# An index limit on the indirect gathers of a graph network kernel

## The chip, the cores and the metric

The kernel runs on one core of one Trainium2 chip. The metric is the device time of one execution in microseconds (us); lower is better. Engines are named as in the profile: PE is the matrix engine (PEld its weight loads), DVE the vector engine, ACT the scalar engine, POOL the GpSimd engine, SP the engine that issues the plain transfers.

## The reference

A graph with 3125 nodes of 128 features and 100000 edges, sorted by destination, goes through four layers. Each ends in `x = layernorm(x + layer(x))`.

```
# layer 0, three relational convolutions in a row, with relu:
agg[n, r] = mean over edges e with dst[e]=n, type[e]=r of h[src[e]]     # r = 0..4
h = sum_r agg[:, r] @ W[r] + h @ root + b
# layer 1: attention over edges, weights exp(-leaky_relu(s1[src] + s2[dst])), then layernorm and elu
# layer 2:
agg[n] = sum over edges with dst[e]=n of edge_weight[e] * x[src[e]];  y = agg @ W.T + b
# layer 3: mean of the 128 edge attributes per destination node, joined to x, then a two-layer MLP
```

## The kernel before

Nodes are padded to 3200 (`TILES` = 25 tiles of 128). Edges stand in chunks of 128, one edge in each partition; `U` = 6 chunks make a group. Because edges are sorted by destination, a tile of destination nodes needs a contiguous run of groups; the kernel computes these runs itself, into `groups` (all tiles) and `rest` (all but tile 0, whose many edges are handled densely by counts).

Each convolution first multiplies the nodes by all five relation matrices and writes the products to a table in HBM, one row for each pair of node and relation: `y1_tab` (16000 rows of 256 floats), `y2_tab` and `y3_tab` (16000 rows of 128 floats). Layer 2 has `z_tab` (3200 rows of 128 floats). The rows of a chunk's source nodes are then gathered, and PE multiplies them by a one-hot matrix of the destinations that DVE makes, which sums them by node. There are four such passes, k = 0 to 3: over `y1_tab`, `y2_tab`, `y3_tab` and `z_tab`. Passes 0 to 2 go over `rest` (120 groups), pass 3 over `groups` (147 groups). In passes 1 and 2 PE also counts how often each source occurs (L1452), for the attention of layer 1, which runs between pass 2 and pass 3.

The work of a group goes round four engines:

- ACT copies the next chunk's column of row numbers into `idx_r[:, q]` (L570). It may do so when the last gather of slot q has landed (`s_msg[k][q]`), and it raises `s_idx[k]`.
- POOL issues one indirect DMA for each chunk (`gather`, L484 to L497): it takes 128 rows of the table by the numbers in `idx_r[:, q]` and puts them in `msg_r[:, q]`, a ring of six slots. Ahead of q = 0 and q = 3 it waits until PE has freed three slots (`s_free[k]`) and ACT has written three columns.
- DVE makes the one-hot matrices (`hot_r`, L983, L886, L890) and in passes 1 and 2 those of the sources (`shot_r`, L1007).
- PE waits for each slot's rows and multiplies (`chunk0` L1387, `chunk1` L1452 and L1474, `chunk2` L1452 and L1507, `chunk3` L1597 and L1598), and frees the slot. Between tiles it has other work: root terms, the dense part of tile 0 (L1414, L1420) and the next table (L1399).

The row numbers are `src * 5 + type` for passes 0 to 2 (`row_i`) and `src` for pass 3 (`src_i`). Padding edges have source 3199 and type 0.

Of the kernel before, what the change touches and what calls it, by code (L numbers as in the profile page):

```python
# [51 lines left out]
def build(nc, x_nodes, x_t, src_c, dst_c, typ_c, wgt_c, dst_rows, attr, node_type, emb, w1, root1, w2, root2,  # L52
          w3, b1r, b2r, emb_parts, gat_w, l2_w, m_w1, m_w2, rows, out):
    ctx = ExitStack()
    with ctx:
# [3 lines left out]
        def sem(name):  # L59
            return ctx.enter_context(nc.semaphore(name))  # L60
# [148 lines left out]
        s_msg = [[sem(f"s_msg{k}_{q}") for q in range(U)] for k in PASS]  # L209
# [28 lines left out]
        def tile_range(eng, what, D, of=groups):  # L238


            return eng.value_load(of[0:1, what, bass.ds(D, 1)])
# [201 lines left out]
        @block.gpsimd  # L443
        def _(pool):

            for s in (*(s for k in PASS for s in s_hot[k]),
                      s_y1_free, s_csum, s_einv_acc, *s_flush.values(), *s_y_free, *s_y_ev, *s_c_ev, *s_c_ev_act, *s_c_free, s_mmev):
                pool.sem_inc(s, 1)
            pool.sem_inc(s_vfree, VD)
            pool.sem_inc(s_wev, 2)  # L450
            pool.sem_inc(s_heavy_out, 32)
            pool.sem_inc(s_cfree, COUNT_SLOTS)
            pool.sem_inc(s_prob_free, 2 * PARTS)
            for k in PASS:
                pool.sem_inc(s_free[k], 2 * U)
                pool.sem_inc(s_idx[k], U)

            def iota_to(to, pattern, base=0, channel_multiplier=0):
                pool.iota(to, pattern=pattern, base=base, channel_multiplier=channel_multiplier,
                          allow_small_or_imprecise_dtypes=True).then_inc(s_const, 1)  # L460

            iota_to(tile_lo[:, :], [[P, TILES]])
            iota_to(tile_hi[:, :], [[P, TILES]], base=P - 1)
            iota_to(chunk_up[:, :], [[1, CPP]], base=1, channel_multiplier=CPP)
            iota_to(chunk_dn[:, :], [[-1, CPP]], base=CHUNKS, channel_multiplier=-CPP)
            pool.memset(ident[:, :], 0.0).then_inc(s_const, 1)
            pool.memset(before[:, :], 1.0).then_inc(s_const, 1)
            pool.wait_ge(s_const, 6)
            pool.affine_select(out=ident[:, :], in_=ident[:, :], compare_op=ALU.not_equal, fill=1.0, base=0,
                               pattern=[[-1, P]], channel_multiplier=1).then_inc(s_const, 1)  # L470
            pool.affine_select(out=before[:, :], in_=before[:, :], compare_op=ALU.is_gt, fill=0.0, base=0,
                               pattern=[[1, 32]], channel_multiplier=-1).then_inc(s_const, 1)
            iota_to(rel_iota[:, :], [[1, R]])
            iota_to(pcol[:, :], [[0, 1]], channel_multiplier=1)
            iota_to(iota[:, :], [[1, NP]])
            iota_to(iota_h[:, :], [[1, HALF]])
            pool.memset(ones[:, :], 1.0).then_inc(s_const, 1)
            pool.memset(zeros_b[:, :], 0.0).then_inc(s_const, 1)
            iota_to(wlo[:, :], [[D4, WN]])
            iota_to(whi[:, :], [[D4, WN]], base=D4 - 1)  # L480
            iota_to(wbase[:, :], [[KEYS, WN]])
            pool.memset(eps[:, :], EPS).then_inc(s_const, 1)

            def gather(k, table, width, of=rest):  # L484

                end = tile_range(pool, P1, TILES - 1, of)
                with pool.Fori(1, end) as p:
                    freed = pool.snap(p * U)
                    for q in range(U):
                        if q % UH == 0:  # L490
                            pool.wait_ge(s_free[k], freed + (q + UH))
                            pool.wait_ge(s_idx[k], freed + (q + UH))
                            pool.sem_inc(s_go, 1)
                        pool.indirect_dma_start(  # L494
                            out=msg_r[:, q, 0:width], out_offset=None, in_=table,
                            in_offset=bass.IndirectOffsetOnAxis(ap=idx_r[:, q:q + 1], axis=0),
                            ).then_inc(s_msg[k][q], 16)  # L497

            pool.wait_ge(s_groups, 1)
            pool.wait_ge(s_win, WN)  # L500
            pool.wait_ge(s_y1_out, TILES * 16)
            gather(0, y1_tab, D0)
            pool.wait_ge(s_y_out[0], TILES * 16)
            gather(1, y2_tab, D1)
            pool.wait_ge(s_y_out[1], TILES * 16)
            gather(2, y3_tab, D1)

            pool.wait_ge(s_z_out, 16)
            gather(3, z_tab, P, groups)
# [1152 lines left out]
```

## Time and profile before

| | |
|---|---|
| Median of 3 runs | 5387.39 us (5375.43 to 5390.09) |
| Profiled execution, own time | 5387.39 us |
| Its span | 5385.6 us, 98227 instructions |
| Mean granted clock of PE | 0.815 of full speed |
| Bytes moved | 492.02 MB in 318265 packets, 91 GB/s |
| Software queue (POOL's gathers) | 108864 packets, 246.74 MB |

The profile is of one execution. Its first section gives each engine's busy time, its second the same by 40 slices of the span; later sections group the instructions by line. A wait is given as the idle time of an engine before an instruction and as what ended it. "issue" means that nothing in the profile ended it. For an indirect DMA on POOL the busy time is the time in which POOL makes the transfer; when the rows land is told apart, 2.4 to 6.2 us after the issue, with a median of 2.7.

### The profile page before, as it was taken

Reading aid. Unit: us, or ns where it says so; the run is one execution under the profiler, and the core shown is the slowest. Engines: PE = TensorE matmul, PEld = TensorE weight load, DVE = VectorE, ACT = ScalarE, POOL = GpSimd, SP = SyncE. Lnnn points to the kernel's source line nnn. Section 1 sums busy time; section 2 is a strip of 40 time slices with the busy share of each in tenths; the row PEclk is TensorE's granted clock in tenths of the full one; section 3 lists DMA queues with packets and bytes.
Section 4 is the critical chain, followed back from the end, with each engine's and each line's share of the span. In section 5 each row is a group of like instructions: output and inputs, shape, how many; then the busy total and the mean of one; then the engine's idle time right before and its main releaser. Section 6 shows DMA issues by size and latency. Waiting matters only on the chain.

```text
span 5385.6 us, 98227 instructions
## 1 busy us (share of the span) xinstructions
PE 4150.9 (77%) x20763; PEld 2938.9 (55%) x20764; DVE 2954.1 (55%) x6694; ACT 964.9 (18%) x3611; POOL 3014.2 (56%) x3064
## 2 busy tenths in 40 slices
PE   4777677778888788888878788887766988898863
PEld 1223265666666555555545555555665766676652
DVE  5444333333322677777777777877893333333335
ACT  0111111111111111111211111112441111111112
POOL 0000066666665677777767777775005777777750
PEclk7678778777777999999999999999785555656666
DMA  2011233333344222222322222322442333333320
GB/s 73 27 44 49 74 97 115 120 115 120 117 123 124 74 71 71 85 92 94 105 89 71 71 82 88 95 94 85 148 157 83 104 103 102 101 103 103 101 71 12
DMA packets 318265, 492.02 MB, mean 91 GB/s; under 512 B 98090, under 2 KB 221228, under 8 KB 314556
## 3 DMA queue, kind: packets, MB, share of 16 engines
q0 software_dynamic: 108864, 246.74, 16.0%
q1 hardware_dynamic: 209372, 244.94, 13.7%
q8 instruction: 12, 0.20, 0.0%
q14 instruction: 17, 0.14, 0.0%
HBM read 406.11 MB, written 85.29 MB: 91 GB/s over the span
## 4 chain that ended last, share of the span: by engine, by line
PE 30%; DMA 26%; issue 19%; POOL 12%; DVE 8%; DVEq 2%; ACT 2%; POOLq 1%; ACTq 0%; SPq 0%
DMA msg_r<-y_tab,idx_r 21%; POOL msg_r L494 12%; PE psum L1452 6%; DMA msg_r<-z_tab,idx_r 4%; PE psum L1387 4%; PE psum L1597 3%; PE psum L1598 2%; PE psum L1267 1%; PE psum L1279 1%; DVE hot_r L983 1%; DVE h_t L1142 1%; PE psum L1549 1%; PE psum L1399 1%; PE psum L1414 1%; PE psum L1299 1%
## 5 line engine op out<-in xcount | busy, mean ns | idle before, releaser
L494 POOL DMA_INDIRECT msg_r<-y_tab,idx_r x2160 | 2163.1, 1001 | 1561.7 <-issue 1185.3
L1452 PE MATMUL psum<-shot_r,hotb_r 128*128 128x400 bf16 x5760 | 1221.9, 335 | 359.2 <-DMA msg_r<-y_tab,idx_r 318.9
L494 POOL DMA_INDIRECT msg_r<-z_tab,idx_r x882 | 844.4, 957 | 630.8 <-issue 584.8
L1452 PEld LDWEIGHTS psum<-shot_r,hotb_r 128*128 128x128 bf16 x5760 | 480.3, 98 | 760.4 <-DMA msg_r<-y_tab,idx_r 404.0
L1007 DVE TENSOR_SCALAR shot_r<-iota_h,edge_g 128x1600 bf16<-128x1600 f16 x1440 | 893.6, 675 | 0.0
L570 ACT COPY idx_r<-row_i 128x1 int32 x2142 | 410.0, 191 | 2456.9 <-DMA msg_r<-y_tab,idx_r 2337.2
L1597 PE MATMUL psum<-msg_r,shot_r 128*128 128x128 f32 x1764 | 636.3, 460 | 143.7 <-DMA msg_r<-z_tab,idx_r 107.3
L1387 PE MATMUL psum<-hot_r,msg_r 128*128 128x128 f32 x2880 | 575.0, 358 | 194.3 <-DMA msg_r<-y_tab,idx_r 101.1
L1387 PEld LDWEIGHTS psum<-hot_r,msg_r 128*128 128x128 f32 x2880 | 486.5, 253 | 300.6 <-DMA msg_r<-y_tab,idx_r 158.3
L1597 PEld LDWEIGHTS psum<-msg_r,shot_r 128*128 128x128 f32 x1764 | 414.3, 292 | 339.2 <-DMA msg_r<-z_tab,idx_r 284.9
L1598 PE MATMUL psum<-msg_r,hot_r 128*128 128x128 f32 x1764 | 521.9, 396 | 0.0
L886 DVE TENSOR_TENSOR shot_r<-iota_h,dst_g 128x384 f32<-128x384 f16 x294 | 165.8, 564 | 623.4 <-PE psum L1598 616.5
L1598 PEld LDWEIGHTS psum<-msg_r,hot_r 128*128 128x128 f32 x1764 | 444.6, 309 | 0.0
L983 DVE SCALAR_TENSOR_TENSOR hot_r<-iota,edge_g,psum 128x128 f32<-128x128 f32 x720 | 202.8, 344 | 420.9 <-PE psum L1325 420.9
L886 DVE TENSOR_TENSOR hotb_r<-iota_h,dst_g 128x384 bf16<-128x384 f16 x480 | 268.6, 559 | 250.5 <-PE psum L1474 138.8
L570 ACT COPY idx_r<-src_i 128x1 int32 x876 | 167.6, 191 | 925.0 <-DMA msg_r<-z_tab,idx_r 883.9
L1474 PEld LDWEIGHTS psum<-hot_r,msg_r 128*128 128x128 f32 x1440 | 259.7, 191 | 51.9 <-issue 0.6
L1507 PEld LDWEIGHTS psum<-msg_r,hot_r 128*128 128x128 f32 x1440 | 259.5, 191 | 51.7 <-issue 0.4
L1474 PE MATMUL psum<-hot_r,msg_r 128*128 128x128 f32 x1440 | 277.6, 275 | 0.0
L1507 PE MATMUL psum<-msg_r,hot_r 128*128 128x128 f32 x1440 | 277.4, 274 | 0.0
L890 DVE TENSOR_TENSOR hot_r<-hotb_r,edge_g 128x384 f32<-128x384 bf16 x480 | 268.2, 559 | 0.0
L869 DVE TENSOR_SCALAR dst_g<-edge_f,tile_lo 128x6 f16 x387 | 102.2, 264 | 215.2 <-DVE hot_r L890 145.4
(276 smaller groups left out, 3795.1 us busy)
## 6 DMA issues: line engine op xcount, KB each, us to landing
msg_r<-in_attr SPq DMA_DIRECT2D x882, 64.0 KB
h_t<-count_tab SPq DMA_DIRECT2D x25, 1600.0 KB, 6.5
count_tab<-w_s SPq DMA_DIRECT2D x48, 800.0 KB, 3.7
msg_r<-y_tab,idx_r POOLq DMA_INDIRECT x2160, 2.7
xn<-heavy_tab SPq DMA_DIRECT2D x76, 320.0 KB
y_tab<-y_s SPq DMA_DIRECT2D x25, 640.0 KB, 2.9
xn<-y_tab SPq DMA_DIRECT2D x25, 640.0 KB, 4.1
y_tab<-y_s SPq DMA_DIRECT2D x50, 320.0 KB
```

Source lines behind the costliest of these rows:

```text
L494: pool.indirect_dma_start(out=msg_r[:, q, 0:width], out_offset=None, in_=table, in_offset=bass.IndirectOffsetOnAxis(ap=idx_r[:, q:q + 1], ...
L570: nc.scalar.copy(idx_r[:, q:q + 1], of[:, q:q + COLS - U + 1][:, bass.ds(c0, 1)]).then_inc(s_idx[k], 1)
L886: return V.tensor_tensor(out=to, in0=iota_h[:, None, 0:P].broadcast_to(shape), in1=dst_g[:, part, None].broadcast_to(shape), op=ALU.is_equal)
L890: return V.tensor_tensor(out=to[:, half, :], in0=ones_in[:, half, :], in1=edge_g[:, plane, half, None].broadcast_to([P, UH, P]), op=ALU.mult)
L983: last = V.scalar_tensor_tensor(out=hot_r[:, q, :], in0=iota[:, 0:P], scalar=edge_g[:, DST, q:q + 1], in1=psum[:, 6 + h, (q - half.start) ...
L1007: V.tensor_scalar(out=shot_r[:, q, :], in0=iota_h[:, :], scalar1=edge_g[:, SRC, q:q + 1], scalar2=None, op0=ALU.is_equal)
L1387: last = T.matmul(acc0(slot, m), msg_r[:, q, m * P:(m + 1) * P], hot_r[:, q, :], start=False, stop=False)
L1452: ins = T.matmul(psum[:, 4 + b, 0:CB], hotb_r[:, q, :], shot_r[:, q, b * CB:(b + 1) * CB], start=first, stop=last)
L1474: return T.matmul(acc(slot), msg_r[:, q, 0:P], hot_r[:, q, :], start=False, stop=False)
L1507: return T.matmul(acc(slot), hot_r[:, q, :], msg_r[:, q, 0:P], start=False, stop=False)
L1597: T.matmul(acc(slot * 2 + 1), one_r[:, q, :], msg_r[:, q, P:2 * P], start=False, stop=False)
L1598: return T.matmul(acc(slot * 2), hot_r[:, q, :], msg_r[:, q, 0:P], start=False, stop=False)
```

## The change

Each of the 3042 indirect DMAs is given a limit for its row numbers, the table's last row, from a register filled once for each pass. A row number above the limit is skipped silently (`oob_is_err=False`) instead of being an error. Everything else is as before.

```
             def gather(k, table, width, of=rest):
 
+                bound = pool.to_reg(table.shape[0] - 1)
                 end = tile_range(pool, P1, TILES - 1, of)
                 with pool.Fori(1, end) as p:
                     freed = pool.snap(p * U)
...
                         pool.indirect_dma_start(
                             out=msg_r[:, q, 0:width], out_offset=None, in_=table,
                             in_offset=bass.IndirectOffsetOnAxis(ap=idx_r[:, q:q + 1], axis=0),
-                            ).then_inc(s_msg[k][q], 16)
+                            bounds_check=bound, oob_is_err=False).then_inc(s_msg[k][q], 16)
```

## Rows read from the trace of the kernel before

**Rows 1.** The page, sections 1 and 2: busy time by engine and by slice.
```profile
PE 4150.9 (77%) x20763; PEld 2938.9 (55%) x20764; DVE 2954.1 (55%) x6694; ACT 964.9 (18%) x3611; POOL 3014.2 (56%) x3064
...
POOL 0000066666665677777767777775005777777750
```

**Rows 2.** The gather line L494: whole span, then pass 0 and pass 1 alone.
```profile
engine op xcount: duration ns min/median/max, first and last start us, forms
L494 POOL DMA_INDIRECT msg_r<-y_tab,idx_r x2160: 938/945/1639, 649.1 to 3734.3; - x197
L494 POOL DMA_INDIRECT msg_r<-z_tab,idx_r x882: 940/944/1327, 4083.1 to 5209.5; - x177
...
L494 POOL DMA_INDIRECT msg_r<-y_tab,idx_r x720: 940/946/1486, 649.1 to 1739.8; - x180
...
L494 POOL DMA_INDIRECT msg_r<-y_tab,idx_r x720: 939/944/1354, 1767.2 to 2750.7; - x180
```

**Rows 3.** POOL in order of time, in pass 3; in brackets the idle time before.
```profile
start us, us, engine line op out<-in xcount [idle before <-releaser]
4311.95 0.94 POOL L494 DMA_INDIRECT msg_r<-z_tab,idx_r  x1 [0.30 <-issue]
4313.20 0.94 POOL L494 DMA_INDIRECT msg_r<-z_tab,idx_r  x1 [0.30 <-issue]
4314.45 0.94 POOL L494 DMA_INDIRECT msg_r<-z_tab,idx_r  x1 [0.30 <-PE psum L1598]
...
4320.69 0.94 POOL L494 DMA_INDIRECT msg_r<-z_tab,idx_r  x1 [0.30 <-PE psum L1598]
```

**Rows 4.** Busy time of each engine in passes 0, 1, 2 and 3.
```profile
core 0: us, PE busy (x) PEld busy (x) DVE busy (x) ACT busy (x) POOL busy (x), PEclk, DMA share, GB/s
649.05:1741.20 1092.15, 850.24 (x4448) 681.73 (x4448) 328.10 (x1945) 167.69 (x783) 685.89 (x720) 0.78 0.38 116
1767.15:2751.70 984.55, 798.48 (x4608) 525.46 (x4609) 774.83 (x1488) 182.37 (x832) 733.70 (x720) 0.99 0.27 85
2751.70:3735.30 983.60, 787.17 (x4691) 527.26 (x4691) 770.53 (x1490) 162.78 (x771) 743.53 (x720) 0.99 0.27 85
4083.10:5211.00 1127.90, 984.44 (x3687) 773.25 (x3688) 391.02 (x874) 178.06 (x924) 844.42 (x882) 0.59 0.36 102
```

**Rows 5.** POOL in order of time, from pass 1 to pass 2.
```profile
2750.67 0.94 POOL L494 DMA_INDIRECT msg_r<-y_tab,idx_r  x1 [0.30 <-issue]
2765.01 0.94 POOL L494 DMA_INDIRECT msg_r<-y_tab,idx_r  x1 [13.39 <-issue]
```

**Rows 6.** Who waited for whom, whole span: us in total, times, longest us.
```profile
ACT idx_r L570 <- DMA msg_r<-y_tab,idx_r: 2337.2, 1879, 23.6
...
ACT idx_r L570 <- DMA msg_r<-z_tab,idx_r: 883.9, 810, 12.9
DVE shot_r L886 <- PE psum L1598: 616.5, 285, 8.5
...
PEld psum L1452 <- DMA msg_r<-y_tab,idx_r: 404.0, 798, 1.9
PE psum L1452 <- DMA msg_r<-y_tab,idx_r: 318.9, 763, 1.7
PEld psum L1597 <- DMA msg_r<-z_tab,idx_r: 284.9, 622, 9.4
POOL msg_r L494 <- PE psum L1387: 207.5, 136, 22.6
```

**Rows 7.** POOL in order of time, at a tile's end in pass 0.
```profile
1025.64 0.94 POOL L494 DMA_INDIRECT msg_r<-y_tab,idx_r  x1 [5.58 <-PE psum L1387]
1026.88 0.95 POOL L494 DMA_INDIRECT msg_r<-y_tab,idx_r  x1 [0.30 <-issue]
```

**Rows 8.** POOL's instructions by line: selects and memsets of two shapes.
```profile
line engine op names shapes xcount | busy us, mean ns | idle before us <-releasers
...
L469 POOL TENSOR_SCALAR_AFFINE_SELECT ident<-ident 128x128 f32<-128x128 f32 x1 | 0.3, 292 | 0.2 <-POOL before L467 0.2
L471 POOL TENSOR_SCALAR_AFFINE_SELECT before<-before 128x32 f32<-128x32 f32 x1 | 0.2, 212 | 0.0
L466 POOL MEMSET ident<- 128x128 f32 x1 | 0.2, 195 | 0.0
...
L467 POOL MEMSET before<- 128x32 f32 x1 | 0.1, 114 | 0.0
```

More of the change, by code:

```diff
@@ L484, in gather @@
             def gather(k, table, width, of=rest):
+                bound = pool.to_reg(table.shape[0] - 1)
                 end = tile_range(pool, P1, TILES - 1, of)
@@ L496, in gather @@
                             in_offset=bass.IndirectOffsetOnAxis(ap=idx_r[:, q:q + 1], axis=0),
-                            ).then_inc(s_msg[k][q], 16)
+                            bounds_check=bound, oob_is_err=False).then_inc(s_msg[k][q], 16)
             pool.wait_ge(s_groups, 1)
```

## The prediction

> **What bounds the kernel now.** I read the page's busy times first [rows 1]. No engine is full over the whole span: PE 77%, POOL 56%, DVE 55%. That says little, since the kernel is a row of stages. The second section of the page shows where POOL works: nothing up to slice 5, 6 to 7 tenths through three gather passes, nothing in the attention stage, 7 tenths in the fourth gather pass. The change touches only POOL's gathers, so those four stages are where to look.
>
> Next I read the gather line itself [rows 2]: 3042 indirect DMAs, all L494, one at a time on POOL. The median issue takes 0.944 to 0.946 us; it is the same for the 1024 bytes a row of pass 0 and the 512 bytes a row of the others, so it is the price of making 128 row transfers, not of the bytes. Between two issues POOL's list in order of time [rows 3] shows 0.30 us in which nothing is recorded. They stand 1.25 us apart, row after row, also at q = 0 and q = 3, where L491 to L493 add two waits and a semaphore increment. So those are hidden, and the 0.30 us is a fixed step between two DMA issues.
>
> The question is how much of each pass is nothing but this step. The busy times by pass [rows 4] answer it; add 0.30 us for each issue to POOL's busy time:
> - pass 3: 844.4 + 882 x 0.30 = 1109.0 of 1127.9 us, 98%.
> - pass 1: 733.7 + 216 = 949.7 of 984.6 us, 96%; pass 2: 743.5 + 216 = 959.5 of 983.6 us, 98%. Of what is left, 13.4 us in the second is one gap between passes [rows 5].
> - pass 0: 685.9 + 216 = 901.9 of 1092.2 us, 83%. The other 190 us POOL waits, mostly for PE at L1387 (207.5 us with the steps in it [rows 6]): at a tile's end PE does its tile work (L1399 to L1420) while all six slots of the ring are full, and POOL stands, as in the 5.58 us gap of [rows 7].
>
> The others in the same rows have room: in pass 1 PE is busy 798.5 us and DVE 774.8 us of 984.6, 6.65 and 6.46 us for a group of six against POOL's 7.9; in pass 3 PE is busy 984.4 of 1127.9. Who waits for whom agrees [rows 6]: PE and PEld at L1452 and L1597 and ACT at L570 wait for gathered rows, DVE at L886 for PE, which frees the slots. POOL is the bound of passes 1, 2 and 3, and of most of pass 0.
>
> **The change part by part.**
> *The register.* `to_reg` is one register instruction at the head of each pass, four in all. It stands behind the wait for the pass's table (L501, L503, L505, L508) beside the `value_load` of the loop's end, so nothing hides it. At the most it is one 0.30 us step each, 1.2 us in all or 0.02%, which I leave out of the sum.
>
> *Nothing is dropped.* The tables have 16000 rows (z_tab 3200); the largest index is that of the padding node 3199, which is 15995 of 15999 and 3199 of 3199. The check never finds a row. The bytes, the packets and the landing times stay, so there is no gain from fewer transfers. No wait moves, no semaphore changes; ACT's copies into idx_r and PE's sums see the same order.
>
> *The check in each issue.* This is the one unknown, called d, in ns for one issue. The trace of before has no checked gather, so d is bounded by rows. From below: nothing, if the generator compares against some limit in any case and the change only gives it another one. From above, by POOL's own compare-and-fill against its memset of the same shape [rows 8]: 292 against 195 ns at 128x128, 212 against 114 ns at 128x32. Both differ by 97 to 98 ns, which is what a separate pass that reads, compares and selects costs beyond writing. The step by size is (292 - 212) / 96 = 0.83 ns for one element of all partitions. If the generator handles the 128 rows one by one, one such step more for each is 128 x 0.83 = 107 ns; if it handles them together, it is one step, about 1 ns. With both, a pass of its own and a step for each row, 204 ns. The one-by-one reading has something for it: 945 / 128 = 7.4 ns a row is about nine such steps for each row, much for a generator that works on many at once. Against the full 97 or 107 ns: the index column is read already, so the reading in those rows is not paid again. I take the middle between 0 and about 100: d = 50 ns, an estimate, and keep 0 and 204 as ends.
>
> *How much of it shows.* In pass 3, 98% of 882 issues, 864. In passes 1 and 2, 97% of 1440, 1397: the ring of six slots is never full there for long, and each issue starts later by what all before it took. In pass 0 a tile's end hides up to one ring, six issues, at each of 24 tiles: 144 of 720, so 576 show. Together 2837 issues.
>
> Sum: 2837 x 0.050 = 142 us, of which pass 3 has 43, passes 1 and 2 have 70, pass 0 has 29. The profiled execution took 5387.39 us for a span of 5385.6, and it is also the median of the three runs (5375 to 5390). So 5387 + 142 = 5529 us, 2.6% slower. By d = 107 it would be 5387 + 304 = 5691, by 204 ns 5966. What is late next: every gathered row by d more than the last, then PE's sums, then the slots. No new wait appears; the known ones of PE for gathered rows grow.
>
> A rule bears on this. POOL's issue time is flat at 0.945 us whatever the width of a row [rows 2]. The Trainium skill, "DMA: Bandwidth & Descriptors", section "SWDGE vs HWDGE vs iDMA", says that for DMAs issued from GpSimd a processor core runs code to compute each descriptor, rather than hardware; by that rule a check is more code, and the trace agrees as far as a time by rows and not by bytes can.
>
> **The rivals.**
> *Free (no change).* The comparison is made in every gather, or is a single step over the whole column. For it: 0.83 ns a step is tiny beside 945. Against: the 7.4 ns a row. Time 5387 us. The line between this and the forecast is 0.3% or 16 us, about what a measurement of this kernel can tell from no change: 16 / 2837 = 5.7 ns an issue.
>
> *Faster.* Naming a limit and dropping offenders silently takes a shorter way through the generator than naming none, for instance because a gather without a limit works out one by itself or is set up for an error. It would be seen in L494's own duration, and decides from 5.7 ns less. Nothing else stops the gain soon, as PE and DVE have 1.2 us a group to spare in pass 1 [rows 4]. With the same 50 ns the other way: 5387 - 142 = 5245 us. Nothing in the trace speaks for it but that 945 ns is long; adding work usually adds time.
>
> *A branch for each row.* Skipping a row makes the generator decide row by row and could double what it does for one. 7.4 ns more a row is 945 ns an issue; 2837 x 0.945 = 2681, time 8068 us. Against it: POOL's durations vary by a few ns only, which looks like straight code, but that is the unchecked form.
> The Trainium skill, "GPSIMD Engine Reference", section "Elementwise — side-by-side cycle accounting", puts data-dependent branching at about 12 cycles an element; at the 1.2 GHz it gives, an estimate of 10 ns a row and 1.28 us an issue, the time would be about 9000 us. No row here shows such a branch.
>
> *PE's clock.* In passes 1 and 2 PE is granted 0.99 of full speed, in pass 3 0.59 at 87% busy [rows 4]. If sparser gathers let the clock fall in passes 1 and 2, PE's 1586 us there could at most double, over the 1968 us of both passes, so up to 1200 us more. Against: PE is busy only 81% there already and holds the clock, and 4% more distance is little. I give it no chance of its own beyond the upper tail.
>
> **How the numbers follow.** A cost of 6 ns or more without a branch 0.53; free 0.32; faster 0.11; a branch for each row 0.04. So faster 0.11, same 0.32, slower 0.57. Likeliest is the first, 5529 us. The range must take in the free case and goes down to 5370 us; upward it goes to 5760 us, d = 131 ns, beyond the 107 ns of the nearest row. It leaves out most of the faster case, the branch, and d between 131 and 204 ns, which is 0.07 of the 0.53: together 0.2.
>
> **What would show it.** L494's median from 0.945 to about 0.995 us, the 0.30 us step unchanged, issues 1.30 us apart; pass 3 about 43 us longer, passes 1 and 2 about 35 each, pass 0 about 29, the stages without gathers unchanged; the same packets and bytes on the software queue. If L494's duration is unchanged and the step of 0.30 us too, the check is free. If the step grows and not the duration, the cost is in handing over the register and not in the generator. It is wrong in its exposure if durations grow by d and the passes by much less than 2837 times it.

## The result and the profile after

| | before | after |
|---|---|---|
| Median of 5 runs | 5384.19 us | 5535.55 us |
| Lowest to highest | 5375.43 to 5390.09 us | 5519.63 to 5539.26 us |
| Profiled execution, own time | 5387.39 us | 5532.0 us |
| Its span | 5385.6 us | 5530.2 us |

The ratio is 1.0277, with a 95% interval of 1.026 to 1.0295: 151 us or 2.8% slower. The forecast was 5529 us, 2.6% slower.

The page of the changed kernel answers to [rows 1]; all lines of the code after the new one stand one number higher. The last line is the software queue's: packets, MB, share of the DMA engines' time.

```profile
PE 4219.1 (76%) x20761; PEld 2975.1 (54%) x20764; DVE 2956.3 (53%) x6694; ACT 964.8 (17%) x3611; POOL 3193.4 (58%) x3064
...
POOL 0000176666664777777767777773007777777750
...
q0 software_dynamic: 108864, 246.74, 16.1%
```

The same 3042 gathers, the same packets and bytes, and POOL is busy for 179 us more. The gather line over the whole span answers to [rows 2]:

```profile
L495 POOL DMA_INDIRECT msg_r<-y_tab,idx_r x2160: 991/998/1577, 643.4 to 3801.4; - x197
L495 POOL DMA_INDIRECT msg_r<-z_tab,idx_r x882: 991/997/1384, 4148.6 to 5354.9; - x177
```

The median went from 945 to 998 ns and from 944 to 997 ns, the shortest from 938 to 991 and from 940 to 991. The median gather pays 53 ns, whatever its table. The busy times by pass answer to [rows 4] (passes 0, 1, 2, 3; columns as there):

```profile
643.38:1765.90 1122.52, 875.91 (x4446) 695.56 (x4447) 325.49 (x1945) 167.64 (x783) 720.21 (x720) 0.76 0.37 113
1790.30:2784.30 994.00, 799.14 (x4610) 525.40 (x4611) 781.44 (x1488) 182.30 (x832) 753.85 (x720) 0.99 0.27 84
2784.30:3802.70 1018.40, 792.34 (x4692) 528.01 (x4689) 765.31 (x1490) 162.72 (x771) 778.73 (x720) 0.99 0.27 82
4148.60:5356.00 1207.40, 1033.79 (x3685) 804.17 (x3686) 393.78 (x874) 178.02 (x924) 933.96 (x882) 0.55 0.34 96
```

Set beside the prediction, in us:

| pass | forecast | measured | POOL's busy time | 53 ns for each gather |
|---|---|---|---|---|
| 0 | +29 | +30.4 | +34.3 | 38.2 |
| 1 | +35 | +9.5 | +20.2 | 38.2 |
| 2 | +35 | +34.8 | +35.2 | 38.2 |
| 3 | +43 | +79.5 | +89.5 | 46.7 |
| sum | +142 | +154.2 | +179.2 | 161.2 |

The rest of the span is 9.6 us shorter (6 us of it ahead of the first gather), which gives the 144.6 us between the two profiled executions. The total is as forecast and two of the four terms are not: pass 1 lost much less, pass 3 almost twice as much. So in those passes something besides the 53 ns changed. One part is POOL's waits, its idle time beyond 0.30 us for each issue: by the busy times they went from 190 to 186 us in pass 0, from 35 to 24 in pass 1, and from 19 to 9 in pass 3; in pass 2 they stayed at 24. So in passes 1 and 3 some 10 us of longer gathers vanished in waits. The other part is the duration of the gathers. It is to be seen in the mean against the median, in the gather's group of the page:

```profile
L495 POOL DMA_INDIRECT msg_r<-y_tab,idx_r x2160 | 2252.8, 1043 | 1539.2 <-issue 1177.8
...
L495 POOL DMA_INDIRECT msg_r<-z_tab,idx_r x882 | 934.0, 1059 | 619.5 <-issue 541.6
```

In pass 3 the mean is 1059 ns with a median of 997, so 882 x 62 = 55 us of POOL's time is in gathers that were lengthened. Before it was 844.4 / 882 = 957 ns with a median of 944 [rows 2, 4], 12 us. The 43 us between them and the 47 us of 53 ns each make 90, and 10 less of waits leave the 80 of the table. In pass 1 the lengthening went the other way: 720 x (1047 - 997) = 36 us after (753.85 / 720 = 1047; the median of pass 1 alone is 997), 720 x (1019 - 944) = 54 us before. So pass 1 has 38 us of the limit, 18 less of lengthening and 11 less of waits.

What lengthens a gather is seen with DVE beside POOL. First the changed kernel in pass 3, then POOL at the same times:

```profile
4401.42 0.56 DVE L887 TENSOR_TENSOR shot_r<-iota_h,dst_g 128x384 f32<-128x384 f16 x1 [1.53 <-PE psum L1599]
...
4405.73 0.61 DVE L887 TENSOR_TENSOR shot_r<-iota_h,dst_g 128x384 f32<-128x384 f16 x1 [3.16 <-PE psum L1599]
...
4400.22 1.00 POOL L495 DMA_INDIRECT msg_r<-z_tab,idx_r  x1 [0.30 <-issue]
4401.52 1.33 POOL L495 DMA_INDIRECT msg_r<-z_tab,idx_r  x1 [0.30 <-PE psum L1599]
...
4405.76 1.00 POOL L495 DMA_INDIRECT msg_r<-z_tab,idx_r  x1 [0.30 <-PE psum L1599]
```

At 4401.42 DVE's one-hot starts 0.10 us ahead of the gather, and the gather takes 1.33 us. At 4405.73 it starts 0.03 us ahead, and the gather takes 1.00 us, while the DVE instruction takes 0.61 instead of 0.56. In the kernel before, the one-hot of pass 3 usually stood on the harmless side:

```profile
4320.67 0.60 DVE L886 TENSOR_TENSOR shot_r<-iota_h,dst_g 128x384 f32<-128x384 f16 x1 [2.54 <-PE psum L1598]
...
4324.53 0.56 DVE L886 TENSOR_TENSOR shot_r<-iota_h,dst_g 128x384 f32<-128x384 f16 x1 [1.66 <-PE psum L1598]
...
4324.44 0.94 POOL L494 DMA_INDIRECT msg_r<-z_tab,idx_r  x1 [0.30 <-issue]
```

It starts 0.02 us ahead of the gather of 4320.69 [rows 3] and 0.09 us after that of 4324.44, and both take 0.94 us. Counted over pass 3, gathers of more than 1.05 us are 46 of 882 before and 174 after. By where the one-hot starts: a start 0.1 us ahead costs the gather some 0.34 us, 0.2 ahead 0.24, 0.3 ahead 0.15, and a start with the gather or after it nothing.

The same holds for the whole trace, in all four passes. Take the gathers that began 0.06 us or more after the start of a DVE instruction that still had 0.16 us or more to run. Where that instruction works on two tensors in SBUF (TENSOR_TENSOR, lines L886, L890, L964 and L1061 of the kernel before), all are lengthened, 317 of 317 before and 457 of 457 after, and all but one in each trace by what was left of the DVE instruction, less 0.13 us. Above, 0.46 us were left, and the gather took 0.33 more. Where it is the source comparison of passes 1 and 2 (L1007, one tensor and one number for each partition), 181 of 184 are lengthened before and 125 of 128 after. Where it is another (copies, a cast, a TENSOR_REDUCE, a small subtraction, and the one-hot of pass 0, whose second tensor is in PSUM), none is lengthened by more than 0.01 us, of 127 before and 172 after. So it is not any DVE work that lengthens a gather. In pass 1 of the changed kernel both cases stand side by side, DVE and then POOL:

```profile
1961.03 0.99 DVE L1019 COPY w_s<-psum 128x800 f32<-128x800 f32 x1 [0.37 <-PE psum L1453]
1961.94 0.55 DVE L887 TENSOR_TENSOR hotb_r<-iota_h,dst_g 128x384 bf16<-128x384 f16 x1
1962.40 1.88 DVE L1008 TENSOR_SCALAR shot_r<-iota_h,edge_g 128x1600 bf16<-128x1600 f16 x3
...
1961.38 1.00 POOL L495 DMA_INDIRECT msg_r<-y_tab,idx_r  x1 [0.30 <-PE psum L1475]
1962.68 1.23 POOL L495 DMA_INDIRECT msg_r<-y_tab,idx_r  x1 [0.30 <-issue]
```

The gather at 1961.38 begins within a copy that runs to 1962.02 and takes 1.00 us; the next begins within the first of three source comparisons, which the profile puts in one line, and takes 1.23.

This also shows where pass 1 gained. The gathers held by a one-hot were 101 before and 106 after, but they began 0.14 us into it before and 0.22 after, and so paid 0.29 us each before and 0.22 after. Those held by a source comparison fell from 107 to 70.

Who waits for whom after, to [rows 6]:

```profile
ACT idx_r L571 <- DMA msg_r<-y_tab,idx_r: 2411.2, 1899, 23.1
...
ACT idx_r L571 <- DMA msg_r<-z_tab,idx_r: 961.4, 814, 13.2
DVE shot_r L887 <- PE psum L1599: 700.0, 291, 8.8
...
PEld psum L1453 <- DMA msg_r<-y_tab,idx_r: 441.4, 835, 1.7
PE psum L1453 <- DMA msg_r<-y_tab,idx_r: 365.2, 917, 1.5
PEld psum L1598 <- DMA msg_r<-z_tab,idx_r: 331.7, 645, 9.6
POOL msg_r L495 <- PE psum L1388: 211.6, 116, 22.1
```

No new kind of wait. Each wait for gathered rows grew (PE at L1453 from 318.9 to 365.2 us, ACT at L571 from 2337.2 to 2411.2 and from 883.9 to 961.4). POOL's wait for PE at a tile's end in pass 0 did not shrink (207.5 to 211.6 us), though its gathers took longer.

### The profile page after: what moved, and what is told of

The parts are those of the page before. It is cut to its first block, busy times and chain, and to the rows that moved or that the text cites. A ratio compares the mean times of both kernels' runs of the same rounds, so it can differ in the third digit from the quotient of the medians.

```text
span 5530.2 us, 98229 instructions
## 1 busy us (share of the span) xinstructions
PE 4219.1 (76%) x20761; PEld 2975.1 (54%) x20764; DVE 2956.3 (53%) x6694; ACT 964.8 (17%) x3611; POOL 3193.4 (58%) x3064
## 3 DMA queue, kind: packets, MB, share of 16 engines
q0 software_dynamic: 108864, 246.74, 16.1%
## 4 chain that ended last, share of the span: by engine, by line
DMA 31%; PE 31%; issue 16%; POOL 11%; DVE 7%; DVEq 2%; ACT 2%; POOLq 1%; ACTq 0%; SPq 0%
DMA msg_r<-y_tab,idx_r 20%; POOL msg_r L495 11%; DMA msg_r<-z_tab,idx_r 10%; PE psum L1453 6%; PE psum L1598 4%; PE psum L1388 3%; PE psum L1599 2%; PE psum L1268 1%; PE psum L1280 1%; DVE h_t L1143 1%; PE psum L1550 1%; PE psum L1300 1%; DVE hot_r L984 1%; PE psum L1400 1%; PE psum L1415 1%
## 5 line engine op out<-in xcount | busy, mean ns | idle before, releaser
L495 POOL DMA_INDIRECT msg_r<-y_tab,idx_r x2160 | 2252.8, 1043 | 1539.2 <-issue 1177.8
L1453 PE MATMUL psum<-shot_r,hotb_r 128*128 128x400 bf16 x5760 | 1222.4, 335 | 397.8 <-DMA msg_r<-y_tab,idx_r 365.2
L495 POOL DMA_INDIRECT msg_r<-z_tab,idx_r x882 | 934.0, 1059 | 619.5 <-issue 541.6
L1453 PEld LDWEIGHTS psum<-shot_r,hotb_r 128*128 128x128 bf16 x5760 | 478.1, 98 | 804.2 <-DMA msg_r<-y_tab,idx_r 441.4
L1008 DVE TENSOR_SCALAR shot_r<-iota_h,edge_g 128x1600 bf16<-128x1600 f16 x1440 | 907.0, 685 | 0.0
L571 ACT COPY idx_r<-row_i 128x1 int32 x2142 | 409.8, 191 | 2530.1 <-DMA msg_r<-y_tab,idx_r 2411.2
L1598 PE MATMUL psum<-msg_r,shot_r 128*128 128x128 f32 x1764 | 659.8, 476 | 176.1 <-DMA msg_r<-z_tab,idx_r 131.2
L1388 PE MATMUL psum<-hot_r,msg_r 128*128 128x128 f32 x2880 | 587.5, 361 | 200.0 <-DMA msg_r<-y_tab,idx_r 106.9
L1598 PEld LDWEIGHTS psum<-msg_r,shot_r 128*128 128x128 f32 x1764 | 428.6, 301 | 388.8 <-DMA msg_r<-z_tab,idx_r 331.7
L1599 PE MATMUL psum<-msg_r,hot_r 128*128 128x128 f32 x1764 | 538.6, 407 | 0.0
L1599 PEld LDWEIGHTS psum<-msg_r,hot_r 128*128 128x128 f32 x1764 | 461.8, 320 | 0.0
L571 ACT COPY idx_r<-src_i 128x1 int32 x876 | 167.6, 191 | 1002.7 <-DMA msg_r<-z_tab,idx_r 961.4
L1508 PEld LDWEIGHTS psum<-msg_r,hot_r 128*128 128x128 f32 x1440 | 259.8, 191 | 51.9 <-issue 0.7
L1508 PE MATMUL psum<-msg_r,hot_r 128*128 128x128 f32 x1440 | 277.6, 275 | 0.0
L1475 PE MATMUL psum<-hot_r,msg_r 128*128 128x128 f32 x1440 | 277.1, 274 | 0.0
```

Of the source, the lines that this page charges most:

```text
L495: pool.indirect_dma_start(out=msg_r[:, q, 0:width], out_offset=None, in_=table, in_offset=bass.IndirectOffsetOnAxis(ap=idx_r[:, q:q + 1], ...
L571: nc.scalar.copy(idx_r[:, q:q + 1], of[:, q:q + COLS - U + 1][:, bass.ds(c0, 1)]).then_inc(s_idx[k], 1)
L1008: V.tensor_scalar(out=shot_r[:, q, :], in0=iota_h[:, :], scalar1=edge_g[:, SRC, q:q + 1], scalar2=None, op0=ALU.is_equal)
L1388: last = T.matmul(acc0(slot, m), msg_r[:, q, m * P:(m + 1) * P], hot_r[:, q, :], start=False, stop=False)
L1453: ins = T.matmul(psum[:, 4 + b, 0:CB], hotb_r[:, q, :], shot_r[:, q, b * CB:(b + 1) * CB], start=first, stop=last)
L1475: return T.matmul(acc(slot), msg_r[:, q, 0:P], hot_r[:, q, :], start=False, stop=False)
```

## The experiments

All kernels but the two of the result carry range assertions on the loads of the loop bounds, in one helper. The base is the kernel before with them. Ratios to the kernel before are given, and ratios to the base as quotients of two of them or of two medians on the same chip.

### The base and the changed kernel with assertions

```
-            return eng.value_load(of[0:1, what, bass.ds(D, 1)])
+            if what == CHUNK:
+                return eng.value_load(of[0:1, what, bass.ds(D, 1)])
+            return eng.value_load(of[0:1, what, bass.ds(D, 1)], min_val=0, max_val=2 * CHUNKS)
```

Expected of the base:

> The kernel before, with range assertions added to the loads of the loop bounds (once or a few times a tile on each engine, none inside the gather loop). It is the base for the other runs. All theories: within 0.3% of the kernel before, 5376 to 5405 us, and POOL's gathers at 0.945 us.

Measured: 5438.01 us, ratio 1.0137 (1.0113 to 1.0162). The expectation of no cost was wrong: the assertions cost 1.4%. In its profile the first gather starts at 681 us instead of 649, and pass 3 takes 1147.6 us instead of 1127.9. The gathers are as they were, 944 ns.

Expected of the changed kernel with them:

> The changed kernel with the same assertions. All theories: 1.025 to 1.031 of the base, gathers at 0.998 us. If the 80 us that pass 3 lost is a matter of when DVE's multiply falls within a gather (my theory: 882 x 53 ns is only 47 us), pass 3's lengthened gathers may be anywhere between 10 and 60 us here; if the check itself costs more over this table, pass 3 is again 80 us longer and its median gather is over 0.998 us.

Measured: 5573.48 us, ratio 1.0382 (1.0358 to 1.0405), so 5573.48 / 5438.01 = 1.025 of the base, 135 us. Busy times of pass 3 in the base, and then in this run:

```profile
4111.80:5259.40 1147.60, 1003.32 (x3688) 792.87 (x3688) 388.67 (x874) 178.02 (x924) 848.38 (x882) 0.56 0.37 101
```

```profile
4199.50:5400.80 1201.30, 1034.86 (x3688) 811.20 (x3688) 402.79 (x874) 178.06 (x924) 909.77 (x882) 0.54 0.35 96
```

Pass 3 is 53.7 us longer, not 79.5. The mean gather is 909.77 / 882 = 1031 ns with a median of 997: 30 us of lengthening, against (962 - 944) x 882 = 16 in the base. The 53 ns are the same and the lengthening is not, so it isn't part of the check's cost. From first to last gather, passes 0, 1 and 2 are 31, 26 and 32 us longer in this pair. The forecast by pass (29, 35, 35 and 43 us) fits this pair better than the one that it was made for.

### The register alone

```
                 bound = pool.to_reg(table.shape[0] - 1)
...
-                            bounds_check=bound, oob_is_err=False).then_inc(s_msg[k][q], 16)
+                            ).then_inc(s_msg[k][q], 16)
```

> The register is filled once for each pass, but the gathers have no limit. Theory that the cost is in the generator's handling of the limit: same as the base within 0.3%. Rival that filling and holding the register costs: up to 2.7% slower.

Measured: 5434.49 us beside the base's 5438.01 on the same chip, a quotient of 0.999; gathers 944 ns. The register costs nothing that can be told from no change.

### An error in place of skipping

```
-                            bounds_check=bound, oob_is_err=False).then_inc(s_msg[k][q], 16)
+                            bounds_check=bound, oob_is_err=True).then_inc(s_msg[k][q], 16)
```

> The limit is given, but a row number above it is an error and not skipped. Theory that comparing costs: the same 0.998 us a gather as with skipping, 1.025 to 1.031 of the base. Rival that being able to skip costs (counting or leaving out rows): 0.945 us a gather or a little more, under 1.01 of the base.

Measured: 5628.09 us, ratio 1.0479 (1.0451 to 1.0507), 1.035 of the base. Its gather line, over the whole span:

```profile
L497 POOL DMA_INDIRECT msg_r<-y_tab,idx_r x2160: 1004/1012/1647, 683.1 to 3887.9; - x197
L497 POOL DMA_INDIRECT msg_r<-z_tab,idx_r x882: 1006/1010/1397, 4236.5 to 5458.2; - x177
```

Neither side had it right. The limit costs also without skipping, so the rival falls; but the form with an error costs 13 to 14 ns more than the one that skips, 66 to 67 ns in place of 53. Skipping is the cheaper of the two.

### The limit in pass 3 alone, and in passes 0 to 2 alone

```
-                bound = pool.to_reg(table.shape[0] - 1)
+                limit = dict(bounds_check=pool.to_reg(table.shape[0] - 1), oob_is_err=False) if k == 3 else {}
...
-                            bounds_check=bound, oob_is_err=False).then_inc(s_msg[k][q], 16)
+                            **limit).then_inc(s_msg[k][q], 16)
```

The second run has `k != 3`.

> The limit in pass 3 alone. Base theory of additive cost: 882 x 53 ns = 47 us, and the lengthening of gathers under DVE's multiply on top, 0 to 45 us, so 1.008 to 1.017 of the base; passes 0 to 2 as in the base. Rival that the earlier passes' delay carries over: less than 1.008.

> The limit in passes 0 to 2 alone. Additive: 576 x 53 + 1397 x 53 = 105 us by the prediction's exposure, less 20 to 30 us that pass 1 gave back in the first profile, so 1.014 to 1.020 of the base; pass 3 as in the base. Each pass's gathers have medians of 0.998 and 0.945 us as its limit says.

Measured: pass 3 alone 5528.48 us, ratio 1.0284 (1.0252 to 1.0317), 1.0284 / 1.0137 = 1.0145 of the base. Passes 0 to 2 alone 5516.67 us, ratio 1.0251 (1.0228 to 1.0275), 1.0112 of the base, less than the 1.014 that was expected at least: some 61 us, where 2160 x 53 ns are 114. The sum, 2.6%, is what the full change has over the base, 2.4 to 2.5%. The groups of the first page, then of the second:

```profile
L497 POOL DMA_INDIRECT msg_r<-y_tab,idx_r x2160 | 2174.8, 1007 | 1593.1 <-issue 1227.5
L497 POOL DMA_INDIRECT msg_r<-z_tab,idx_r x882 | 935.6, 1061 | 632.6 <-issue 536.3
```

```profile
L497 POOL DMA_INDIRECT msg_r<-y_tab,idx_r x2160 | 2256.3, 1045 | 1572.8 <-issue 1239.5
L497 POOL DMA_INDIRECT msg_r<-z_tab,idx_r x882 | 850.2, 964 | 642.0 <-issue 580.7
```

Pass 3 has a mean of 1061 ns with the limit and 964 without; in the kernels where all gathers have it, it was 1059 and 1031, where none has it 957 and 962. So the lengthening of pass 3 comes with the limit in pass 3, and not from the delay of the passes before. 882 gathers bear more than half of the loss, and 2160 the rest. In the second run the lengthening fell by 12 us in passes 1 and 2, and POOL's waits in passes 0 to 2 fell by 35, of which 19 in pass 0. The first run missed its expectation for the passes without a limit: passes 1 and 2 are 9 and 11 us longer than in the base, which is the growth of their lengthening (43 to 53 us and 62 to 73). So the lengthening of a pass differs by some 10 us between kernels though nothing was done to its gathers. In both runs all medians stand 3 ns higher than in the others (947 and 1000 ns); why, no run shows.

### What a row costs

Each gather is made as two of 64 rows. Both take the first 64 row numbers, so half of the edges are left out and half are summed twice.

```
+                        for part in (slice(0, P // 2), slice(P // 2, P)):
-                        pool.indirect_dma_start(
-                            out=msg_r[:, q, 0:width], out_offset=None, in_=table,
-                            in_offset=bass.IndirectOffsetOnAxis(ap=idx_r[:, q:q + 1], axis=0),
...
+                            pool.indirect_dma_start(
+                                out=msg_r[part, q, 0:width], out_offset=None, in_=table,
+                                in_offset=bass.IndirectOffsetOnAxis(ap=idx_r[0:P // 2, q:q + 1], axis=0),
...
```

The waits of ACT and PE for landed rows, not shown, count twice as much for each slot.

> Each gather of 128 rows is made as two gathers of 64 rows, without a limit; both halves take the row numbers of partitions 0 to 63, so half of the edges are left out and half are summed twice. It gives the generator's time by rows: if it is all by rows, 0.47 us each; if all fixed, 0.945 us each.

> The same with the limit. If the check is done row by row (53 ns / 128 = 0.41 ns a row), each gather of 64 rows is 26 ns longer than in the run without it; if it is a fixed piece of work for each gather, 53 ns longer, and the whole kernel pays it 6084 times.

Measured: 8694.69 us without the limit and 8970.56 us with it, one run each. The gathers without it, and with it:

```profile
L497 POOL DMA_INDIRECT msg_r<-z_tab,idx_r x1764: 899/904/1287, 6385.2 to 8518.9; - x196
```

```profile
L498 POOL DMA_INDIRECT msg_r<-z_tab,idx_r x1764: 937/942/1330, 6556.2 to 8795.0; - x196
```

A gather of 64 rows takes 904 ns, one of 128 rows 944. So 64 rows more cost 40 ns, 0.6 ns a row, and a straight line through the two leaves 864 ns that don't go by rows. The limit costs 38 ns with 64 rows and 53 with 128: neither all fixed nor all by rows, but by these two points 23 ns for a gather and 0.23 ns a row, an estimate, since medians of the same gather differ by 3 ns between kernels. And the price is paid in full here, where POOL alone is the bound: 6084 x 38 ns are 231 us, the lengthening grew from 80 to 126 us (in pass 3 from 3 to 40), and the two make the 275.9 us by which the kernel is slower.

### A limit that skips the rows

In pass 3 the limit is 0, so that nearly all rows are skipped and stale ones are summed.

```
-                bound = pool.to_reg(table.shape[0] - 1)
+                limit = dict(bounds_check=pool.to_reg(0 if k == 3 else table.shape[0] - 1), oob_is_err=False)
...
-                            bounds_check=bound, oob_is_err=False).then_inc(s_msg[k][q], 16)
+                            **limit).then_inc(s_msg[k][q], 16)
```

> As the changed kernel, but in pass 3 the limit is 0, so nearly every row is skipped and stale rows are summed. If rows above the limit leave the list of transfers, the software queue has up to 28 percent fewer packets and the gather may be shorter or, with a branch for each row, longer than 0.998 us. If they only are made empty, the gather stays at 0.998 us and the packets at 108864.

Measured: 5552.95 us, one run. The gather line and the software queue:

```profile
L497 POOL DMA_INDIRECT msg_r<-z_tab,idx_r x882: 992/997/1381, 4200.7 to 5377.1; - x177
...
q0 software_dynamic: 108864, 189.40, 12.9%
```

A gather that skips everything takes the 997 ns of one that skips nothing. The packets stay at 108864, and 57.3 of 246.74 MB are gone, all but a trace of pass 3's 882 x 64 KB. Rows above the limit stay in the list and carry nothing. If there is a branch for each row, skipping costs POOL the same as not skipping. The rows land sooner (median 2.1 us after the issue, 2.8 in the changed kernel's pass 3), and the mean gather is 1017 ns instead of 1031: another timing of the ring, another lengthening.

### Which DVE instruction lengthens the gather

I first took it for the multiply behind the one-hot. In these two runs it is done for one column of each chunk's 128, which leaves out the edge weights; the first has no limit, the second has it.

```
-                        scaled(hot_r, one_r, half, WGT).then_inc(s_hot[3][h], 1)
+                        V.tensor_tensor(out=hot_r[:, half, 0:1], in0=one_r[:, half, 0:1], in1=edge_g[:, WGT, half, None],
+                                        op=ALU.mult).then_inc(s_hot[3][h], 1)
```

> The base, with DVE's multiply of pass 3 (the one-hots by the edge weights, 128x384) done for one column of each chunk's 128, so the weights are left out. Theory that a gather is held while that multiply runs: no lengthened gathers in pass 3 (base 13 us), pass 3 10 to 20 us shorter. Rival that gathers lengthen for another reason: still 10 us or more.

> As the run before, with the limit on all gathers. Theory: without the long multiply pass 3 is 882 x 53 ns = 47 us longer than in the run without the limit, within 5 us, and has no lengthened gathers, so the excess of 33 us over that in the changed kernel is the multiply's. Rival that the check costs more in pass 3: again 70 to 80 us longer.

Measured: 5451.93 us, ratio 1.0134 (1.0109 to 1.0159), without the limit; 5589.93 us, ratio 1.038 (1.0356 to 1.0403), with it. The groups of pass 3, first and second run:

```profile
L496 POOL DMA_INDIRECT msg_r<-z_tab,idx_r x882 | 836.4, 948 | 649.5 <-issue 588.1
```

```profile
L497 POOL DMA_INDIRECT msg_r<-z_tab,idx_r x882 | 930.8, 1055 | 633.1 <-issue 538.3
```

Without the limit the lengthening went to 882 x 4 = 4 us, though pass 3 became only 6 us shorter. With it, it is 882 x 55 = 49 us, as large as ever, and pass 3 is 76 us longer than without, as the rival said. So the multiply isn't needed for it. It holds gathers too, as the counts of the result say: of the base's 16 us in pass 3, 10 are of gathers that began within it, and those went. The same run in order of time, DVE and then POOL, names the one-hot:

```profile
4401.90 0.56 DVE L889 TENSOR_TENSOR shot_r<-iota_h,dst_g 128x384 f32<-128x384 f16 x1 [3.45 <-PE psum L1602]
4402.49 0.16 DVE L1184 TENSOR_TENSOR hot_r<-shot_r,edge_g 128x3 f32<-128x3 f32 x1
...
4400.73 1.00 POOL L497 DMA_INDIRECT msg_r<-z_tab,idx_r  x1 [0.30 <-issue]
4402.03 1.29 POOL L497 DMA_INDIRECT msg_r<-z_tab,idx_r  x1 [0.30 <-PE psum L1602]
4403.63 1.00 POOL L497 DMA_INDIRECT msg_r<-z_tab,idx_r  x1 [0.30 <-issue]
```

The one-hot starts 0.13 us ahead of the gather and ends at 4402.46; the gather takes 0.29 us more. The next at 4403.63 is not touched. The rival's mechanism, a check that costs more in pass 3, falls too, since the median stays at 1.00 us and the lengthened gathers are those with a one-hot running at their start.

### The one-hot a little later

A small DVE instruction goes ahead of each one-hot of pass 3, in the changed kernel with assertions.

```
                         dve.wait_ge(s_free[3], p * U + half.stop)
+                        V.tensor_tensor(out=inv_g[:, 0:3], in0=inv_g[:, 3:6], in1=inv_g[:, 3:6], op=ALU.add)
```

> The changed kernel with assertions, and in pass 3 a small DVE instruction (128x3) ahead of each one-hot, which starts DVE's one-hot some 0.1 to 0.2 us later. Theory of the instant: gathers are lengthened where DVE's one-hot starts less than 0.4 us ahead of the gather and is still running when it begins, and not where it starts with the gather or after it; the limit moved that start from after to ahead. So a later start takes the lengthening away: under 15 us in pass 3 instead of 29 to 54, pass 3 15 to 35 us shorter than with the limit alone, 1.032 to 1.036 of the kernel before where the changed kernel with assertions has 1.038. Rival that lengthening comes with the limit itself or with DVE's load: 29 us or more again, and 1.038 or more.

Measured: 5561.73 us, ratio 1.0341 (1.0314 to 1.0369). The group of pass 3 (count, busy us, mean ns, idle before):

```profile
L497 POOL DMA_INDIRECT msg_r<-z_tab,idx_r x882 | 903.6, 1024 | 637.4 <-issue 538.0
```

The ratio is in the range that the theory gave, but not by its means. The lengthening is 882 x 27 = 24 us, less than the 30 of the run without the delay and more than the 15 expected, and pass 3 is only 5 us shorter (1195 us from its first gather to its last, against 1200). Passes 0 to 2, which the edit doesn't touch, are each 4 to 5 us shorter as well. The small instruction put the one-hot off by 0.08 us only, as DVE begins the next instruction before the record of the last ends. The gathers of more than 1.05 us went from 101 to 79, and each gather that began 0.06 to 0.4 us into a one-hot is lengthened as before. So this run doesn't contradict the theory and doesn't show that moving DVE's start gains anything.

## Why the prediction came out as it did

*The bound.* Right as to the engine. POOL was busy for 179 us more, and the four passes became 154 us longer. The step of 0.30 us stayed. The run with two gathers of 64 rows for each chunk, in which POOL alone is the bound, passes the cost on in full.

*The register, and that nothing is dropped.* Right: 0.999 of the base for the register, and packets and bytes as before. The stages without gathers did not stay quite unchanged, as the prediction had it, but were 9.6 us shorter; no run says why.

*The cost in each issue, d = 50 ns.* The size was close, 53, and the argument for it was not sound. The prediction read 945 / 128 as 7.4 ns a row and took that as a sign of row-by-row work at nine steps a row. The runs with 64 rows show 0.6 ns a row and some 864 ns fixed. One duration at one size can't be divided into a fixed part and a part by rows. The two rows of memset and select gave a fair size for the upper end, but that a middle between 0 and 100 hit 53 was luck. By the two sizes it is 23 ns and 0.23 ns a row.

*How much shows, by pass.* Here a step failed. The numbers of pass 0 (+29 forecast, +30.4) and pass 2 (+35, +34.8) came as said. Pass 1 (+35, +9.5) and pass 3 (+43, +79.5) did not, and their errors of -25.5 and +36.5 us nearly cancel, so that the total of 5529 us came within 7 us of 5535.55 is in part luck. So is pass 0: the prediction let a tile's end hide 144 issues, but POOL's waits fell by 4 us only and its wait for PE at L1387 grew; 3 us less of lengthening did the rest. The step took each gather to grow by d and nothing else, and 97 or 98% of it to show. In fact POOL's waits took up 11 us in pass 1 and 10 in pass 3, and gathers are lengthened, by up to 0.4 us in passes 1 and 3, where a DVE instruction on two tensors in SBUF or a source comparison is running at their start. The longer distance between gathers moves that coincidence: 12 to 55 us in pass 3, 54 to 36 us in pass 1. With assertions in the kernel the same change has 16 to 30 us in pass 3. This part isn't a cost of the check but of the timing, and it is why the same edit cost 79.5 us in pass 3 in one pair of kernels and 53.7 in the other (43 us more of lengthening against 15). That it was to be seen in the profile before, where the mean of the y gathers is 1001 ns and the median 945 [rows 2, 4], the prediction missed.

The Trainium skill, "SBUF — State Buffer", section "Who interferes with whom", says that a DVE instruction with two inputs in SBUF contends with a GpSimd instruction that reads SBUF. The trace agrees: the one-hot has two such inputs, a gather must read its column of row numbers, and it is held when the one-hot began 0.1 us ahead (1.33 us). Its section "SBUF: two separate sides" says that whichever of the two starts first has the shared port pair for its whole instruction. The trace agrees where DVE is first, since the extra time goes by what is left of DVE's instruction. It does not agree where the gather is first: with the one-hot only 0.03 us ahead, the gather took 1.00 us and the DVE instruction was longer by 0.05 us, far from a whole gather. The first of the two sections also infers that a tensor_tensor does not hold up a DMA made by GpSimd; here 317 of 317 such gathers were held, and the measurement decides. That it is the reading of the row numbers which waits was not tried by itself.

*The rivals.* Free: no, by 53 ns. Faster: no. A branch for each row that costs what the prediction gave it: no, since 128 rows cost only 53 ns and a gather that skips all rows takes the same 997 ns as one that skips none. PE's clock: it stayed at 0.99 in passes 1 and 2. In pass 3 it fell from 0.59 to 0.55, and PE's busy time there rose from 984 to 1034 us, but PE still had room in 1207 us, and the 53 ns, the lengthening and the waits of POOL add up to the 80 us without it.

Open are two things: why the longer distance between gathers moved the start of a gather further into DVE's instructions in pass 1 and left pass 2 about the same (64 and 61 us), and whether pass 3's share can be had back by an order of work that keeps DVE off the gather's start.

## What to carry to other kernels

Where POOL issues one gather after another and waits for nothing else, every nanosecond of a gather is in the total: count the issues, and multiply by what of the pass is nothing but issue and step. Where it has waits, they may take up part, as here in pass 1 and pass 3. A limit on the row numbers of a gather is not free here (53 ns in 945), so where the indices are known to be in range it can be left out, and if it is wanted, skipping is cheaper than an error. Compare the mean with the median of a repeated instruction: here the gap between them was gathers held by DVE, it moved when the rhythm changed, and a forecast by pass should carry such a gap as its uncertainty.

## What the runs showed of the hardware that I had not expected

- A gather of 64 rows takes 904 ns and one of 128 rows 944 on POOL: two gathers of half the rows cost nearly twice as much (8694.69 us for the kernel).
- A limit costs 53 ns with skipping and 66 to 67 ns with an error, for 128 rows.
- Skipped rows keep their packets (108864) and lose their bytes (246.74 to 189.40 MB), and don't change POOL's time.
- A DVE instruction with two tensors in SBUF that started 0.1 us ahead of a gather held it for some 0.34 us, and in general for what was left of it less 0.13 us (456 of 457 gathers after the change); one that started with it or after it held it for nothing. Copies, a TENSOR_REDUCE and an instruction whose second tensor was in PSUM held none of 172.
- Range assertions on the loads of loop bounds, some for each tile on each engine, cost 1.4% of this kernel.
